# Graph layer with residual norm: extra transposes at the start, and VectorE's first work in another order

## What was changed

On the PE, a helper `warm(n)` transposes the identity n times into z3, which nothing uses yet: 14 times before the first transposes of x, 8 times between the first set and the second. On VectorE, ahead of slot 0, only the low parts of w1x, x of step 0 and w2 remain. The low parts of w3 and w1a and step 0's bias come in slot 0, after its h_lo; the index rows, now the helper `spare_rows`, come in slot 1, after its h_lo.

```diff
+            def spare_rows():
+                dve.wait_ge(constants, 5)
+                dve.wait_ge(dst_loaded, 32)
+                # spare, dst_f, n_above, to_spare_all, below: the same
+                # instructions and waits as those removed below
...
             low_of_weight(0, "w1x")
             low_of_x(Step(0, 0))
-            for n, name in enumerate(("w2", "w3", "w1a")):
-                low_of_weight(n + 1, name)
-            dve.wait_ge(constants, 5)
-            dve.wait_ge(dst_loaded, 32)
-            nc.vector.tensor_copy(spare[:, :], spare_i[:, :]).then_inc(spare_known, 1)
...
-            dve.wait_ge(spare_known, 6)
-            dve.wait_ge(biases_loaded, 48)
-            add_bias3(dve, nc.vector, Step(0, 0))
+            low_of_weight(1, "w2")
 
             def slot(s):
                 if exists(s + 1):
                     low_of_x(s + 1)
                 if exists(s):
                     low_of_h(s, z1, h1_hi, h1_lo, h1_relu, h1_high, h1_split)
+                if s.c == 0:
+                    low_of_weight(2, "w3")
+                    low_of_weight(3, "w1a")
+                    dve.wait_ge(biases_loaded, 48)
+                    add_bias3(dve, nc.vector, s)
+                if s.c == 1:
+                    spare_rows()
...
+            def warm(n):
+
+                for _ in range(n):
+                    nc.tensor.transpose(z3[:, 0, 0:LANES], identity[:, :], identity[:, :])
+
+            warm(14)
             transpose_x(Step(0, 0))
+            warm(8)
             transpose_x(Step(0, 1))
```

More of the change, by code:

```diff
@@ L719, in mark_out_row @@
                                         ALU.add).then_inc(out_known, 1)
+            def spare_rows():
+                dve.wait_ge(constants, 5)
+                dve.wait_ge(dst_loaded, 32)
+                nc.vector.tensor_copy(spare[:, :], spare_i[:, :]).then_inc(spare_known, 1)
+                nc.vector.tensor_copy(dst_f[:, 0:GROUPS * SUB], dst_i[:, 0:GROUPS * SUB]
+                                      ).then_inc(dst_f_known, 1)
+                nc.vector.tensor_copy(dst_f[0:edge_lanes, GROUPS * SUB:CHUNKS],
+                                      dst_i[0:edge_lanes, GROUPS * SUB:CHUNKS]).then_inc(dst_f_known, 1)
+                nc.vector.memset(n_above[:, :], 0.0).then_inc(spare_known, 1)
+                dve.wait_ge(spare_known, 2)
+                dve.wait_ge(dst_f_known, 2)
+                whole, part = GROUPS * SUB, slice(GROUPS * SUB, CHUNKS)
+                nc.vector.scalar_tensor_tensor(
+                    out=to_spare_all[:, 0:whole].rearrange("p (g j) -> p g j", j=SUB),
+                    in0=dst_f[:, 0:whole].rearrange("p (g j) -> p g j", j=SUB), scalar=-1.0,
+                    in1=spare[:, :].unsqueeze(1).to_broadcast([LANES, GROUPS, SUB]),
+                    op0=ALU.mult, op1=ALU.add).then_inc(spare_known, 1)
+                nc.vector.scalar_tensor_tensor(
+                    out=to_spare_all[0:edge_lanes, part], in0=dst_f[0:edge_lanes, part], scalar=-1.0,
+                    in1=spare[0:edge_lanes, 0:TAIL_SUB], op0=ALU.mult, op1=ALU.add
+                ).then_inc(spare_known, 1)
+                dve.wait_ge(spare_known, 4)
+                nc.vector.tensor_tensor(below[:, 0:whole], dst_f[:, 0:whole], to_spare_all[:, 0:whole],
+                                        ALU.subtract).then_inc(spare_known, 1)
+                nc.vector.tensor_tensor(below[0:edge_lanes, part], dst_f[0:edge_lanes, part],
+                                        to_spare_all[0:edge_lanes, part], ALU.subtract
+                                        ).then_inc(spare_known, 1)
+                dve.wait_ge(spare_known, 6)
```

## What the kernel has to compute

```python
aggr = segment_sum(edge_attr_256, dst, num_segments=50000)
h = relu(concatenate([x, aggr], axis=-1) @ W1 + b1)
h = relu(h @ W2 + b2)
out = layernorm(x + (h @ W3 + b3), axis=-1)      # eps 1e-5
```

## The kernel as it stood

| what | value |
|---|---|
| median time | 1314.68 us |
| profiled execution: its own time | 1314.39 us |
| its span in the profile | 1312.6 us |
| PE busy | 1271.3 us (97%) |
| VectorE (DVE) busy | 1158.1 us (88%) |
| ScalarE (ACT) busy | 980.4 us (75%) |
| granted PE clock, mean | 0.991 |

### Profiler output for the unedited kernel

How to read it: one execution, slowest core, us unless ns; L and a number is a source line. 1 busy time by engine, 2 the same in 40 slices (tenths; PEclk the granted TensorE clock), 3 DMA queues, 4 the chain that set the end, 5 groups by cost and what they waited for, 6 DMA issues and landing times.

```text
span 1312.6 us, 25871 instructions
## 1 busy us (share of the span) xinstructions
PE 1271.3 (97%) x7662; PEld 1120.8 (85%) x7662; DVE 1158.1 (88%) x2538; ACT 980.4 (75%) x1703; POOL 510.1 (39%) x528
## 2 busy tenths in 40 slices
PE   6999999999999999999999999999999999999991
PEld 5888888888888888888888888888998888888880
DVE  4888888888888999999999999999978888888882
ACT  5787878787878788878888888888866666656561
POOL 0000000000000555655655656556233666767654
PEclk9999999999999999999999999999999999999996
DMA  9566776677653668777687787786533444344421
GB/s 292 187 243 240 269 260 240 242 264 261 247 212 145 199 198 253 205 214 245 205 225 227 201 248 207 210 244 173 179 119 112 130 121 141 131 137 139 135 74 47
DMA packets 94277, 256.70 MB, mean 196 GB/s; under 512 B 17174, under 2 KB 31248, under 8 KB 81852
## 3 DMA queue, kind: packets, MB, share of 16 engines
q1 hardware_dynamic: 63408, 207.28, 45.2%
q0 software_dynamic: 30816, 48.78, 16.7%
HBM read 116.43 MB, written 142.03 MB: 197 GB/s over the span
## 4 chain that ended last, share of the span: by engine, by line
PE 95%; issue 1%; DMA 1%; ACT 1%; DVE 1%; POOL 1%; POOLq 0%; DVEq 0%
PE z L894 57%; PE z L935 26%; PE xT L862 10%; PE xT L949 3%; POOL out_dram L550 1%; DMA out_dram<-y,out_at 1%; DMA xin<-in_x_dram 0%; DVE h_lo L663 0%; ACT h_hi L580 0%; ACT z L582 0%; ACT x_hi L572 0%; DVE x_lo L655 0%; DVE y L829 0%; ACT y L635 0%; DVE above L702 0%
## 5 line engine op out<-in xcount | busy, mean ns | idle before, releaser
L580 ACT ACTIVATE h_hi<-z,bias 128x512 fp32r<-128x512 f32 (+1 forms) x492 | 339.7, 690 | 196.9 <-PE z L894 189.8
L582 ACT ACTIVATE z<-z,bias 128x512 f32<-128x512 f32 (+1 forms) x492 | 324.6, 660 | 0.0
L663 DVE TENSOR_TENSOR h_lo<-z,h_hi 128x1024 fp32r<-128x1024 f32 (+1 forms) x246 | 297.3, 1208 | 3.0 <-ACT z L582 2.9
L655 DVE TENSOR_TENSOR x_lo<-xT,x_hi 128x1024 fp32r<-128x1024 f32 (+1 forms) x122 | 148.4, 1217 | 74.3 <-ACT x_hi L572 72.6
L512 POOL DMA_INDIRECT aggr_table<-sums,add_at x98 | 166.4, 1698 | 110.6 <-DMA aggr_table<-sums,add_at 68.7
L935 PE MATMUL z<-hi_w,h_hi 128*128 128x256 f32 (+1 forms) x980 | 198.7, 283 | 2.1 <-DVE y L829 2.1
L935 PE MATMUL z<-hi_w,h_lo 128*128 128x256 f32 (+1 forms) x980 | 196.6, 281 | 0.0
L935 PE MATMUL z<-lo_w,h_hi 128*128 128x256 f32 (+1 forms) x980 | 196.6, 282 | 0.0
L635 ACT ACTIVATE y<-y,minus_mean,rstd 128x256 f32<-128x256 f32 (+1 forms) x344 | 183.0, 595 | 1.1 <-DVE minus_mean L778 1.1
L834 DVE BATCH_NORM_STATS2 stats<-y 128x6 f32<-128x256 f32 (+1 forms) x490 | 172.2, 414 | 6.1
L935 PEld LDWEIGHTS z<-hi_w,h_hi 128*128 128x128 f32 (+1 forms) x980 | 159.0, 189 | 12.2 <-issue 2.2
(11 more groups left out here) (82 smaller groups left out, 2046.2 us busy)
## 6 DMA issues: line engine op xcount, KB each, us to landing
aggr_table<-zeros SPq DMA_DIRECT2D x40, 1280.0 KB, 9.8
out_dram<-y SPq DMA_DIRECT2D x48, 1024.0 KB, 4.0
xin<-in_x_dram SPq DMA_DIRECT2D x47, 1024.0 KB
dst_add<-in_dst_dram SPq DMA_DIRECT2D x48, 256.0 KB, 4.2
e_in<-in_edge_attr_dram SPq DMA_DIRECT2D x24, 512.0 KB, 5.1
x_edge<-xg SPq DMA_DIRECT2D x24, 512.0 KB
xin<-x_edge SPq DMA_DIRECT2D x24, 512.0 KB, 5.0
xg<-in_x_dram,x_from POOLq DMA_INDIRECT x98
```

Of the source, the lines that this page charges most:

```text
L580: nc.scalar.activation(hi[:, step.slot(2), m, 0:N], z[:, m, 0:N], ACT.Relu, bias=bias[:, m:m + 1]).then_inc(high_done, 1)
L582: nc.scalar.activation(z[:, m, 0:N], z[:, m, 0:N], ACT.Relu, bias=bias[:, m:m + 1]).then_inc(relu_done, 1)
L655: nc.vector.tensor_tensor(lo[:, :, 0:N], xT[:, :, 0:N], hi[:, :, 0:N].bitcast(FP32), ALU.subtract).then_inc(x_split, 1)
L663: nc.vector.tensor_tensor(lo[:, step.slot(2), :, 0:N], kept[:, :, 0:N], hi[:, step.slot(2), :, 0:N].bitcast(FP32), ALU.subtract).then_inc( ...
```

## On the chip

About level: a run takes 0.15% less time than it did.

Over 22 executions of each kernel the median goes from 1315.8 us to 1314.14 us; the ratio of the times, taken over all executions and not from the two medians, is 0.9985 (95% interval 0.9979 to 0.9992): faster, clear of noise, and by less than 0.2%. The predicted 1313.4 us was 0.7 us low, inside its range of 1312.3 to 1314.8.

What follows compares the result with a forecast made beforehand. The prediction took the matrix engine as the bound, busy 1271.3 of the 1312.6 us span. An h_lo start 1.3 us earlier, with moved work free, gave 1314.68 - 1.3 = 1313.4 us, range 1312.3 to 1314.8.

Steps and rivals of the forecast that it cites:

- what is gained at the start reaches the end one for one: Wait ahead of step 1's first layer: every later instruction is chained to it, so the gain reaches the end about one for one.
- The shorter chain: Step 0 up to h_lo: faster second transposes, then ScalarE limits; h_lo starts 1.3 us earlier, near 15.35 instead of 16.65.
- up to 0.4 us had been allowed for: First real transposes of x: 14 extra ones end near 6.1 us, so this set may start 0.4 us late.
- the last weight: ScalarE's a_hi copy in step 0: the late weights hold it and do not move, so it ends near 12.95 us.
- VectorE's order decides whether the warm-up is worth anything: VectorE before h_lo: it had idled only 0.40 us, so with the old order the warm-up brings at most 0.4 us.
- Moved work also cost nothing: VectorE: two weight splits and about 1.2 us of index rows fall into later idle time and cost nothing.
- step 1's layer one keeps its full rate: Matrix engine in step 1's layer one: unstated in the forecast, which subtracted 1.3 us and charged nothing for half rate.
- The sum: Whole kernel: 1314.68 - 1.3 = 1313.4 us, called no change by the 0.2% bound, chance 0.88.
- the strongest way to slower: Before step 1: matrix engine idles up to 3.4 us, falls to half rate; twelve matmuls take 2.8 us more, 1316.2 us; slower 0.04.
- the kernel before has one time: Base of the forecast: a single time of 1314.68 us for the kernel before, with no levels mentioned.

## Looking back

### Why the prediction was right, and which step failed

The measured gain of 1.7 us (median 1315.8 to 1314.14 us) was made in the first 26 us, and its main cause is the rate of the matrix engine there: with work ahead of its first real transposes it reaches full rate before step 0's layer one. That does two things. The chain of waits through step 0 is 1.23 us shorter in the trace of the change (without VectorE's new order only 0.26 of it arrives), and the kernel's upper level (11 of 22 executions before, at 1316.28 to 1317.61 us) is gone. Against these two the clock falls in or after the longer gap ahead of step 1, which cost 1.54 us in the traced execution; 16 of the 22 executions are of the level that shows it.

Six profiled executions show that what comes later hardly counts. Next to the kernel before and the changed one they are of the 22 extra transposes alone, of VectorE's new order alone, and of both kernels with the matrix engine's gap ahead of step 1 filled by transposes of the identity (16 with the change, 14 before). The table gives the start of step 2's layer one and the start of the last scatter on GpSimd, and the difference of the two:

| kernel | time of the execution | step 2's layer one | last scatter | difference |
|---|---|---|---|---|
| before | 1314.39 | 25.86 | 1303.05 | 1277.19 |
| with the change | 1314.71 | 26.16 | 1303.35 | 1277.19 |
| extra transposes alone | 1315.54 | 27.01 | 1304.18 | 1277.17 |
| VectorE's order alone | 1317.27 | 28.36 | 1305.86 | 1277.50 |
| change, gap filled | 1312.83 | 24.26 | 1301.46 | 1277.20 |
| before, gap filled | 1315.95 | 27.05 | 1304.56 | 1277.51 |

The last column moves by 0.34 us, the start of step 2 by 4.1 us. That what is gained at the start reaches the end one for one was right.

**The shorter chain: right, with a size that varies.** The forecast was 1.3 us, with ScalarE limiting once the matrix engine is faster. The low part of step 0's hidden rows started at 15.46 us instead of 16.69, a gain of 1.23 us. The transposes ended at 10.95 us instead of 12.04, and the 0.84 us that ScalarE had waited for the matrix engine ahead of its first activation was gone. Two details differed. The first transposes of x were not held up by the 14 extra ones (5.73 us against 5.71), where up to 0.4 us had been allowed for. And what held ScalarE's copy of step 1's x last was the bias transfer (0.18 us of wait), not the last weight. That copy started at 12.11 us; in the trace of the change with its gap filled the bias landed at 11.71 us instead of 12.09, the copy started at 11.74, and the low part at 15.08, a gain of 1.61 us. So the size depends on when the loads land.

**That VectorE's order decides whether the warm-up is worth anything: right.** The forecast was at most 0.4 us for the extra transposes with the old order. With them alone, step 1's layer one started at 17.80 us, 0.26 us earlier than before; with both parts at 16.83 us. The new order alone left the time where it was (ratio 1.0002, 0.9993 to 1.0011, with both levels of before). Moved work also cost nothing: the matrix engine's list of waits gained no entry for VectorE, although the low part of step 0's second hidden rows moved from 26.11 to 27.12 us behind the index rows.

**That step 1's layer one keeps its full rate: this step failed.** The sum took the 1.3 us as the whole effect. In the trace after the change the matrix engine, idle for 3.08 us ahead of that layer where it had idled 2.68, fell to a granted clock of 0.50 in the window from 18 to 20 us, and the layer took 4.60 us instead of 3.06: 1.54 us given back, which turned a gain of 1.23 into a loss of 0.30 in that execution (at 1314.71 us the second slowest of 22). With 16 transposes of the identity put into the gap the granted clock stayed at 1.00 and the median was 1313.09 us, a further 1.05 us lower, with ten of eleven executions at 1312.62 to 1313.37. So the fall of the clock is the cause of the changed kernel's upper level (16 of 22 executions). The prediction had named this as the strongest way to slower, but priced it at 2.8 us, for all twelve matmuls at double length. At half rate a pair of them starts 0.85 us after the one before, against 0.47 at full rate, so even six pairs would have cost 2.3 us by these rows (an estimate). And the clock fell after the layer had begun and was back before its end, so it cost 1.54.

**That the kernel before has one time: this went unsaid in the sum, and was wrong.** It took 1314.68 us as the base, 1.1 us under the median of the 22 executions. In half of its executions (11 of 22) the kernel took 1316.28 to 1317.61 us. The one profiled execution of that level, of the kernel with VectorE's new order alone, shows how: layer one of step 0 ran at half rate up to 15.2 us instead of 13.35 (a late rise of the rate), so that step 1 began 1.07 us later, and then the clock fell ahead of step 1 as well, which brought the rest of 2.50 us. The kernel before with only its gap filled shows the late rise as well (its step 1 began at 19.26 us instead of 18.06) but no fall, and none of its eleven executions was above 1316.33 us. In the trace of the change the engine works without a stop from 2.69 us to 8.3 us, and in all three traces with the 22 extra transposes it is at full rate ahead of step 0's first matmul; no execution of the changed kernel was above 1315.18 us.

**Where luck helped.** The gain of the medians, 1.7 us, is near the forecast 1.3, yet it is made of other terms: the prediction did not count the removal of the upper level as a gain, nor the fall of the clock in the gap as a loss. The 33 later executions of the kernel before had their median at 1316.63 us, with which the same change would show 2.5 us.

The Trainium skill, in "TensorE: Matmul & The Clock Gate", section "Part 1: The HAM clock gate", says that the chip judges the engine's activity on a schedule that does not start with the kernel, so the same kernel shows different numbers of slow matmuls in different executions. The traces agree: with the same matrix work at the same times, to 0.02 us, in the first 11.7 us, the rate doubled once near 13 us (in the trace of before) and once near 15.5 us (with VectorE's new order alone). The page also says that the ramp costs under 1% of a typical kernel; here the two levels of before lie about 0.2% apart, which agrees.

Open: three executions of the kernel with the extra transposes alone were at 1316.5 to 1317.0 us, and none was caught in a trace; so it is not shown that the extra transposes bring the early full rate in every execution of that kernel. Of the upper level before only one execution was traced, in a kernel that stands in for it; whether late rise and fall come together in all of its executions (they spread over 1.3 us) is not shown. The lower level of the changed kernel has no trace of its own either; the kernel with the gap filled stands in for it.

### What to carry to other kernels

Warming the matrix engine ahead of its first real work pays only as far as the next engine in the chain can follow; look at what else stands in that engine's queue, and move both together. Then look for the next gap: making the engine finish earlier lengthens the idle time behind it, and the clock can be lost there; the last transposes to add are those that fill that gap and end before its releaser does (here 16, taking 1.91 us, which left 1.35 us of idle time and the clock at 1.00). Where a start-up stretch decides, ask for many executions and treat each trace as one of several levels: three times and one trace can all be of the same one.

### What the runs showed of the hardware

The granted clock fell in a gap of 2.68 us in one execution (VectorE's new order alone) and did not fall in one of 2.68 us in another (the kernel before), both ahead of the same layer, so the length of the gap alone does not decide. In two of the three traces with a fall the matrix engine was at work again when it came: after the gap of 3.08 us, with the change, the first pair of matmuls took 0.78 us and the second 1.06, and after the gap of 3.83 us, with the extra transposes alone, it ran two pairs of matmuls at full length (0.70 and 0.63 us) before they went to 1.06 us.

Transposes alone brought the engine to full rate: with the change it had run nothing else when, from 7.27 us on, eight of them took 1.04 us, against 1.94 for eight at half rate. The moment varied: with the extra transposes alone the same eight took 1.69 us.

The column of the granted clock does not show the half rate at the kernel's very start. In the execution with the late rise (VectorE's new order alone) it reads 1.00 in the first window, with pairs of matmuls at 1.05 us instead of 0.63 until 15.2 us:

```profile
12.00:14.00 2.00, 2.00 (x7) 1.52 (x6) 0.82 (x1) 1.01 (x1) 0.00 (x0) 1.00 0.87 140
...
20.00:22.00 2.00, 2.00 (x6) 1.52 (x6) 2.00 (x3) 0.00 (x0) 0.00 (x0) 0.50 1.05 410
```

In both windows PE is busy for all of its 2 us, with 7 and 6 matmuls, and the pairs that start at 12.67 and 20.12 us both take 1.05 us. So the rate is the same, and only the second window is marked: at the start the length of a matmul tells the rate, not the column.
